# Retention in four-head tiles with scores in eight banks, the shared expert joined with the biases, and the second cross attention's banks

**Profile.** The page is one execution under the profiler, slowest core; times in us unless marked ns, Lnnn a source line. Parts: engine busy times, 40 slices in busy tenths (PEclk is TensorE's granted clock), DMA queues, the critical chain, the costliest instruction groups (busy, mean ns, idle before and its releaser), DMA issues.

```text
span 105.6 us, 2282 instructions; the slowest of 8 cores (103.2 to 105.6 us)
## 1 busy us (share of the span) xinstructions
PE 97.6 (92%) x729; PEld 72.6 (69%) x729; DVE 56.9 (54%) x172; ACT 51.1 (48%) x110; POOL 19.9 (19%) x29
## 2 busy tenths in 40 slices
PE   4969999999999999998999999998999998989990
PEld 1357897787677777748998955985944775664570
DVE  3575352178858574625969752771464496043331
ACT  0504125954694557776775000389810454672080
POOL 0222002820252600269000021000402101302000
PEclk9999999999999999999999999999999999999999
DMA  1999999999999820000000000000000000000000
GB/s 37 128 248 199 254 394 381 328 306 318 317 350 346 323 106 0 0 6 0 0 3 0 6 0 0 0 0 0 0 6 3 0 0 0 6 6 0 0 0 25
DMA packets 2457, 10.81 MB, mean 102 GB/s; under 512 B 276, under 2 KB 1037, under 8 KB 1805
## 3 DMA queue, kind: packets, MB, share of 16 engines
q1 hardware_dynamic: 2013, 9.85, 29.2%
q10 hardware_dynamic: 432, 0.81, 4.1%
HBM read 10.60 MB, written 0.07 MB: 101 GB/s over the span
## 4 chain that ended last, share of the span: by engine, by line
PE 76%; DVE 8%; issue 5%; ACT 4%; DMA 2%; POOLq 1%; DVEq 0%; ACTq 0%
PE psum L328 41%; PE psum L547 5%; PE psum L506 3%; PE psum L492 3%; PE psum L640 3%; PE psum L556 3%; PE psum L346 3%; PE psum L524 3%; DMA x_sb<-x 2%; DVE nmax L897 2%; PE psum L495 2%; PE psum L342 2%; PE psum L707 2%; PE psum L352 1%; PE psum L358 1%
## 5 line engine op out<-in xcount | busy, mean ns | idle before, releaser
L328 PE MATMUL psum<-warm_b 128*128 128x512 bf16 (+1 forms) x71 | 19.4, 408 | 1.7 <-DVE warm_b L794 1.5
L328 PEld LDWEIGHTS psum<-warm_b 128*128 128x128 bf16 x71 | 7.1, 105 | 8.9 <-issue 4.5
L1324 POOL TENSOR_TENSOR rstd<-ag,half_n 128x1 f32<-128x1 f32 x6 | 3.2, 541 | 36.0 <-DVE ag L779 31.8
L1123 ACT ACT_TABLE_LOAD x6 | 7.7, 1283 | 2.6 <-DVE v L808 2.5
L328 PE MATMUL psum<-hT,moe_sb 128*128 128x128 f32 (+1 forms) x68 | 8.4, 278 | 0.0
L1363 POOL TENSOR_TENSOR p_s<-p_c,p_l 128x512 f32<-128x512 f32 x4 | 5.1, 1276 | 16.2 <-ACT p_l L1212 13.9
L328 PEld LDWEIGHTS psum<-hT,moe_sb 128*128 128x128 f32 (+1 forms) x68 | 7.8, 189 | 0.1
L769 DVE TENSOR_TENSOR o_t<-psum,inverse 128x128 f32<-128x128 f32 x12 | 3.0, 287 | 9.0 <-ACT inverse L1224 7.9
L897 DVE TENSOR_REDUCE nmax<-psum 128x4 f32<-128x992 f32 x6 | 7.1, 1186 | 0.5 <-PE psum L475 0.5
L769 DVE TENSOR_TENSOR arena<-psum,rows_sb 128x512 f32<-128x512 f32 (+1 forms) x8 | 4.5, 558 | 4.6 <-PE psum L328 4.5
L328 PEld LDWEIGHTS psum<-hT,xat_sb 128*128 128x128 f32 x48 | 5.5, 192 | 1.2 <-issue 1.2
(11 more groups left out here) (228 smaller groups left out, 203.4 us busy)
## 6 DMA issues: line engine op xcount, KB each, us to landing
ret_sb<-ret SPq DMA_DIRECT2D x1, 2048.0 KB, 27.5
xat_sb<-xat SPq DMA_DIRECT2D x3, 512.0 KB, 10.2
xat_sb<-xat SPq DMA_DIRECT2D x1, 1280.0 KB, 13.6
down_sb<-down SPq DMA_DIRECT2D x1, 1152.0 KB, 22.7
moe_sb<-moe SPq DMA_DIRECT2D x1, 1104.0 KB, 16.2
moe_sb<-moe SPq DMA_DIRECT2D x1, 1024.0 KB, 19.4
rows_sb<-rows SPq DMA_DIRECT2D x1, 632.0 KB, 11.1
xat_sb<-xat ACTq DMA_DIRECT2D x1, 512.0 KB, 7.4
```

The lines of the kernel that those rows point to most:

```text
L328: return mm(out, w, m, start=True, stop=True)
L1123: A(warm[:, at:at + 1], ones_f[0:1, 0:1], func)
L1324: P.tensor_tensor(rstd[:, 0:1], ag[:, 1:2], half_n[:], ALU.pow).then_inc(s["ln_rstd"], 1)
```

**Old kernel.**

| | us |
|---|---|
| time before, median of 3 (106.53 to 107.17) | 107.03 |
| the profiled execution's own time | 107.12 |
| its span, slowest core (3) | 105.6 |
| spans of the other cores | 103.2 to 105.2 |
| TensorE busy in that span | 97.6 (92%) |
| TensorE in the chain that ended last | 76% of the span |
| dummy products (psum<-warm_b) busy | 19.4 |

**Task.**

```python
# mixture: y = sum_e w_e * down_e(silu(gate_e + bg_e) * (up_e + bu_e)) + sum_e w_e * bd_e + shared expert
# retention, 8 heads of 128; rope turns the first 64 of them, in pairs (2n, 2n+1)
Q = _rope(X @ W_Q); K = _rope(X @ W_K); V = X @ W_V
Q, K, V = (silu(Q), silu(K), silu(V))
A = einsum('bhqc,bhkc->bhqk', Q, K) * D          # D: decay, zero above the diagonal
out = (swapaxes(A, -2, -1) @ V).sum(axis=1)      # summed over heads, then a group norm of 16 groups
# cross attention, 8 heads of 64; the keys are 120 rows of context and 128 of x
attn = softmax(concat(q @ k_x.T, q @ k_l.T)); out = (attn @ v) @ Wo
```

**Patch.** Retention: the swapped projections are gone; the rotated parts of q and k are laid out as 32 even columns of four heads in a tile of 128 rows, and 32 odd ones in another, and VectorE turns them with four products and four half-width sums. The scores of a head are one product of 64 rows (kept) and two of 32 rows (turned), each head in a bank of its own; the decay is laid on in three operations. Mixture: gate and up of the shared expert are one product; its hidden rows and the routing weights share one tile (tail), and its down projection and the experts' biases are one product. Cross attention: the last sums come before the first projections; in the second one, the scores of the last unit, its sums, its weighted values and the projection have other banks, so one wait on a normalisation is gone, and the second scores wait for the first maximum only. Three banks of dummy products stand ahead of the mixture where there were eight.

```diff
-DOWN, NDOWN = columns(("bd", D), ("wd_s", D), ("wd", EPAIRS * D))
+DOWN, NDOWN = columns(("rest", D), ("wd", EPAIRS * D))
...
-RET, NRET = columns(("q_swap", 512), ("q_rot", 512), ("q_kept", 512), ("k_swap", 512), ("k_rot", 512), ("k_kept", 512),
-                    ("v", 1024))
+RET, NRET = columns(("q_rot", 512), ("k_rot", 512), ("q_kept", 512), ("k_kept", 512), ("v", 1024))
...
-        r_even, r_odd = ([cut(2 * n + i).rearrange("p (h t) -> p h t", h=4) for i in range(2)] for n in (3, 4))
-        r_heads = (r_even, r_odd)
-        SCORES = (2, 3, 5, 6)
+        r_rot, r_kept = ([cut(2 * n + i).rearrange("p (h t) -> p h t", h=4) for i in range(2)] for n in (3, 4))
+        SCORES = (2, 3, 4, 5, 6, 7, 0, 1)
...
+        def scores_bank(a, u):
+            return 0 if a == 1 and u == 1 else 2 + 2 * (u % 2)
         def sums_in(a, u):
-            return bank(1 if u == UNITS[a] - 1 else 7, 2 * S)
+            last = u == UNITS[a] - 1
+            return bank(((7, 1), (4, 5))[a][last], 2 * S)
         def weighed_in(a, u, i):
-            b = 0 if u == UNITS[a] - 1 and i else 6
+            last = u == UNITS[a] - 1
+            b = ((6, 0), (2, 3))[a][i] if last else 6
             return bank(b)[:, i * S:(i + 1) * S]
+        def projected_in(a):
+            return bank((2, 7)[a], D)
...
-                    n, b = unit_no(a, u), 2 + 2 * (u % 2)
+                    n, b = unit_no(a, u), scores_bank(a, u)
                     pe.wait_ge(s["at_q_out"], group_no(a, min(u, 1)) + 1)
                     pe.wait_ge(s["at_k_out"], group_no(a, min(u, 1)) + 1)
                     if u >= 2:
                         pe.wait_ge(s["at_probs"], n - 1)
                     if a == 1 and u == 1:
-                        pe.wait_ge(s["at_max"], n + 1)
+                        pe.wait_ge(s["at_max"], n)
...
-                    if n:
+                    if n and not (a == 1 and u == 1):
...
-                        last = mm(bank(2, D), o_t[:, p, :], part(w, table, "o", p * D, D), start=(a == 0 and p == 0),
+                        last = mm(projected_in(a), o_t[:, p, :], part(w, table, "o", p * D, D), start=(a == 0 and p == 0),
...
-                if a == 1:
-                    lay(bank(2, D), res[3][:])
-                else:
+                sums(units - 1)
+                if a == 0:
                     pe.wait_ge(s["o0_in"], 16)
                 for u in range(units - 2):
                     project(u)
-                sums(units - 1)
                 weigh(units - 1)
                 project(units - 2)
...
             lay_bias(bank(6, E), "br")
-            keep_warm(4 * BANK, 7)
             pe.wait_ge(s["ln_var"], EXPERTS + 1)
-            keep_warm(4 * BANK, 7)
+            keep_warm(3 * BANK, 7)
...
-                    last = one(bank(b + j % 2, S, slice(0, EI)), part(moe, MOE, name + "_s"), hT[:])
+                    last = one(bank(b + j % 2, S), part(moe, MOE, "wg_s", 0, 2 * EI), hT[:])
...
-            one(bank(0, S, slice(0, 3 * E)), w_3[:], ident_b[:]).then_inc(s["mo_wt"], 1)
+            one(bank(0, S, slice(0, 3 * E)), w_3[:], ident_b[:])
+            tr(bank(0, 2 * S, slice(0, E))[:, S:], w_all[:], ident).then_inc(s["mo_wt"], 1)
...
-            hidden("wu", QUADS)
...
-            mm(bank(7, D), hid_s[:], part(down, DOWN, "wd_s")[0:EI, :], start=False, stop=False, skip_group_check=True)
-            mm(bank(7, D), w_f[:], part(down, DOWN, "bd")[0:3 * E, :], start=False, stop=False, skip_group_check=True)
+            mm(bank(7, D), tail[:], part(down, DOWN, "rest"), start=False, stop=False, skip_group_check=True)
...
-            for kind, first in (("q", 1), ("k", 4)):
-                for b, name in enumerate(("swap", "rot", "kept")):
-                    for p in range(4):
-                        last = one(bank(first + b)[:, p * S:(p + 1) * S], part(ret, RET, f"{kind}_{name}", p * 128, 128),
-                                   hT[:])
-                    last.then_inc(s["re_" + kind], 1)
+            for b, name in ((1, "q_rot"), (6, "k_rot"), (2, "q_kept"), (3, "k_kept")):
+                for p in range(4):
+                    last = one(bank(b)[:, p * S:(p + 1) * S], part(ret, RET, name, p * 128, 128), hT[:])
+                last.then_inc(s["re_" + name], 1)
             one(bank(7), hT[:], part(ret, RET, "v", 0, BANK)).then_inc(s["re_v"], 1)
-            pe.wait_ge(s["re_qrot"], 1)
+            pe.wait_ge(s["re_qrot"], 2)
             one(bank(1), hT[:], part(ret, RET, "v", BANK, BANK)).then_inc(s["re_v"], 1)
-            for i, b in enumerate(SCORES):
-                if i < 2:
-                    pe.wait_ge(s["re_qs"], 3 + i)
-                    pe.wait_ge(s["re_ks"], 3 + i)
-                for p in range(2):
-                    h = 2 * (i // 2) + p
-                    last = one(bank(b)[:, p * S:(p + 1) * S], r_heads[i % 2][0][:, h, :], r_heads[i % 2][1][:, h, :])
+            def head_scores(h, tile, rows_, i, first):
+                return mm(bank(SCORES[h], S), tile[0][rows_, i, :], tile[1][rows_, i, :], start=first,
+                          stop=False, skip_group_check=True)
+            def four_scores(g):
+                for h in range(4 * g, 4 * g + 4):
+                    head_scores(h, r_kept, halves[h % 2], h // 2, True)
+                pe.wait_ge(s["re_qrs"], 1)
+                pe.wait_ge(s["re_krs"], 1)
+                for odd in range(2):
+                    for i in range(4):
+                        last = mm(bank(SCORES[4 * g + i], S), r_rot[0][32 * i:32 * i + 32, 2 * odd + g, :],
+                                  r_rot[1][32 * i:32 * i + 32, 2 * odd + g, :], start=False, stop=(odd == 1),
+                                  skip_group_check=True)
                 last.then_inc(s["re_a"], 1)
+            pe.wait_ge(s["re_qks"], 1)
+            pe.wait_ge(s["re_kks"], 1)
+            four_scores(0)
             pe.wait_ge(s["re_vs"], 2)
-            for i in range(len(SCORES)):
-                pe.wait_ge(s["re_ad"], i + 1)
-                for p in range(2):
-                    h = 2 * (2 * (i // 2) + p) + i % 2
-                    last = mm(bank(0, D), r_a[:, (2 * i + p) * S:(2 * i + p + 1) * S], r_v[:, h * D:(h + 1) * D],
-                              start=(i == 0 and p == 0), stop=(i == len(SCORES) - 1 and p == 1))
+            four_scores(1)
+            for h in range(RH):
+                pe.wait_ge(s["re_ad"], 1 + (h >= 4) + (h >= 6))
+                last = mm(bank(2, D), r_a[:, h * S:(h + 1) * S], r_v[:, h * D:(h + 1) * D], start=(h == 0),
+                          stop=(h == RH - 1))
             last.then_inc(s["re_out"], 1)
...
             turn_h(XATT1, 1)
-            keep_warm(3 * BANK, 7)
+            lay(projected_in(1), res[3][:])
+            keep_warm(BANK, 6)
             cross(1, XATT1)
...
-                if some[0] == 0:
+                if some[0] == 0 and j < QUADS:
...
-                        out, up, b, g = hid_s[:], bank(3 + j % 2, S, slice(0, EI)), vec("bu_s")[0:EI, :], si_s[:]
+                        out, up, b, g = tail[EI:, :], bank(1 + j % 2, S, slice(EI, 128)), vec("bu_s")[EI:, :], si_s[EI:, :]
...
+            V.tensor_scalar(w_all[:], *share_, None, ALU.mult)
...
-            for i, (kind, first) in enumerate((("q", 1), ("k", 4))):
-                for n, (t_, b, name) in enumerate(((t_sin, first, "sinA"), (t_cos, first + 1, "cosA"))):
-                    dve.wait_ge(s["re_" + kind], n + 1)
+            even, odd = slice(0, 2 * S), slice(2 * S, 4 * S)
+            for i, (kind, b) in enumerate((("q", 1), ("k", 6))):
+                dve.wait_ge(s[f"re_{kind}_rot"], 1)
+                for t_, name in ((t_sin, "sinA"), (t_cos, "cosA")):
                     mul(split(t_[i][:], 4), split(bank(b), 4), wide(row(name), 4)).then_inc(s[f"re_{kind}rot"], 1)
                 dve.wait_ge(s[f"re_{kind}rot"], 2)
-                add(t_rot[i][:], t_cos[i][:], t_sin[i][:]).then_inc(s[f"re_{kind}sum"], 1)
-            for i, b in enumerate(SCORES):
-                dve.wait_ge(s["re_a"], i + 1)
-                mul(split(r_a[:, 2 * i * S:2 * (i + 1) * S], 2), split(bank(b, 2 * S), 2), wide(row("decay"), 2))\
-                    .then_inc(s["re_ad"], 1)
+                V.tensor_tensor(t_rot[i][:, even], t_cos[i][:, even], t_sin[i][:, odd], ALU.subtract)
+                add(t_rot[i][:, odd], t_cos[i][:, odd], t_sin[i][:, even]).then_inc(s[f"re_{kind}sum"], 1)
+            for group, first, h, n in ((1, 2, 0, 4), (2, 6, 4, 2), (2, 0, 6, 2)):
+                dve.wait_ge(s["re_a"], group)
+                mul(split(r_a[:, h * S:(h + n) * S], n), split(psum[:, first * BANK:(first + n) * BANK], n)[:, :, 0:S],
+                    wide(row("decay"), n)).then_inc(s["re_ad"], 1)
...
-            A(w_f[:], bank(0, S, slice(0, 3 * E)), ACT.Copy).then_inc(s["mo_wt_out"], 1)
+            A(tail[0:E, :], bank(0, 2 * S, slice(0, E))[:, S:], ACT.Copy).then_inc(s["mo_wt_out"], 1)
...
-            low, high = slice(0, ROT), slice(ROT, 128)
```

(70 more changed lines are left out.)

**Outcome.** New time over old: 0.968, so faster.

The changed kernel takes 103.58 us (103.10 to 103.74, 4 runs) against 107.05 us before: a ratio of 0.968, 95% interval 0.963 to 0.972, so 3.5 us. The forecast was 102.3 us (100.8 to 104.4). Times are medians of all executions, but a ratio leaves out slow ones, those with a die at a lower clock or over 1.5% above the kernel's fastest; where that matters, both times are given.

The account below looks back on a forecast made before the run. TensorE was taken to bound the kernel nearly everywhere (92% busy, 76% of the chain). The terms 0.6 + 0.8 + 0.5 + 1.8 + 1.0 = 4.7 us gave 102.3 us, likely 100.8 to 104.4.

Parts of the forecast that it names:

- The dummy products ahead of the mixture: Ahead of the mixture: three dummy products instead of eight let the transpose follow its input xn, 0.8 us won.
- First cross attention: End of the first cross attention: last sums ahead of eight projection pieces, so the last inverse no longer follows them, 0.6 us.
- Mixture: Mixture: a pair of tail pieces and the shared up projection go, a transpose comes, 0.5 us won.
- the price of the pieces: Mixture: tail pair priced at 0.42 us, the up projection's two pieces at 5.59/48 us, the added transpose at 0.1.
- Retention: Retention: 16 of 48 projection pieces go and the outputs end near 74.7 instead of 76.5, 1.8 us won.
- the last silu: Retention: the turned k is ready near 70.3 and its silu near 71.1.
- the scores behind it: Retention: two score groups behind the turned k's silu take 1.5 to 1.8 us, decay and outputs 1.9.
- Second cross attention: Second cross attention: fewer waits for scores and last weighting, half the projection under the last inverse, 1.0 us together.
- The first part: Second cross attention: second scores no longer wait for the second maximum, only 0.3 us won.
- the 0.7: Second cross attention: last weighting skips the first normalisation's wait, half the projection runs under the last inverse, 0.7 us.
- The strongest danger named: Mixture: fewer dummy products halve the granted clock, costing 6.6 us, time 108.9 us; chance of slower 0.03.

Follow-up runs that it names:

- the first four experiments: Changed kernel: lists shifted, 102.64 us; dummy banks back, 103.80 us. Kernel before: second cross attention's banks and order alone, 106.03 us; new retention alone, 105.89 us.
- the last two experiments: Kernel before with the mixture's part alone, 115.43 us; changed kernel with the joined down product in two, 112.68 us; both on a chip with lowered clocks.

**Why it came out between the forecast and the time before.**

The kernel is 3.5 us faster because TensorE's path got shorter in five stretches, most of all in retention (1.38 us) and the mixture (0.98). The sum of 4.7 us that was forecast had the right places; the time came out within its range, but of the five terms only one, the dummy products, had its size. The largest error was the second cross attention, and the mixture's surplus made up for part of it by luck.

- **The dummy products ahead of the mixture.** Forecast: without five of eight banks the transpose follows its input, 0.8 us. Measured: 0.74 us; they had held back a transpose whose input was ready. With the eight banks put back the stretch is 5.46 us again, without them 4.72. The clock was granted in full in this stretch on the cores compared.
- **First cross attention.** Forecast: with the last sums ahead of the first projections the last inverse no longer follows them, 0.6 us. Measured: 0.36 us; the step held and was too large. Before, the fifth of the last eight projection pieces started 0.42 us after the fourth instead of 0.11, waiting for the last normalisation, and the one behind it lost 0.07 more; after, both of these steps are 0.11 us, so that this wait, some 0.38 us, was all that there was to win. The new order was not tried alone here.
- **Mixture.** Forecast: one pair of tail pieces at 0.42 us and two pieces of the up projection at 0.11 go, a transpose of 0.1 comes, 0.5 us. Measured: 0.98 us. The step that failed is the price of the pieces. The two down products of 64 and 96 rows cost 0.84 us together and the joined one 0.27 (57.86 to 58.13), so that 0.57 went and not 0.42. The four pieces of the shared gate and up, with 64 columns, held TensorE for 0.58 us (56.19 to 56.77), and the pieces next to them stood 0.09 and 0.10 us further from their neighbours than usual; the two joined pieces take 0.22, so that some 0.55 went and not 0.22. The two savings, less 0.11 for the transpose, make 1.0 us, an estimate from the pieces' starts. With the mixture's part alone on the kernel before, the stretch was 15.99 us, 0.97 less. With the joined down product taken in two (64 and 32 rows) the mixture went from 15.98 to 16.66 us. It is the change of form and not the few rows that costs: pieces that follow their like are at most 0.11 us apart, and where height or width changes, two steps in a row are about 0.1 us longer, 0.2 us for a change. From 96 to 128 rows nothing is added. The change of height was tried by a run, that of width is only read from the trace. The Trainium skill, TensorEngine Tiling (Array Packing), Key Properties, has it that "Changing tiling mode (not just tile) drains the TensorE"; the traces agree, with these 0.2 us a change.
- **Retention.** Forecast: the turned k's silu 6.3 us after the first projection, then two score groups in 1.5 to 1.8 us, decay and outputs in 1.9, together 1.8 us less. Measured: 1.38 us, and the same with the new retention alone on the kernel before (its stretch 10.33 us, the kernel 105.89 us, 0.990 of before). Up to the last silu the estimate held: 6.19 us after the first projection. The step that was mis-sized is the scores behind it, which took 2.03 us (69.31 to 71.34): three of the four runs of products lie behind that silu, at 0.65 to 0.73 us each. 16 pieces of 32 rows take as long as 8 of 64 rows; the four row groups do overlap (0.041 us a piece against 0.11 for a full one), but a head now has six pieces where it had two, and each run begins with a change of height: by the pieces' starts some 0.2 us of each run is the change and 0.43 the pieces, so 0.6 of the 2.03 us are changes of height.
- **Second cross attention.** Forecast: 0.3 us because the second scores no longer wait for the second maximum, and 0.7 because the last weighting no longer waits for the first normalisation and half of the projection runs under the last inverse. Measured: 0.26 us, the main miss. The first part came: the first weighting starts 7.23 us into the stretch where it was 7.55. The step that failed is the 0.7, for two reasons. One is a pause in an engine's own instruction list, which the forecast did not know. With eight idle waits more in ScalarE's list and one in VectorE's, and nothing else changed, this stretch went from 12.88 to 12.47 us; with this attention's new banks and order alone on the kernel before it was 12.47 too, and with the new retention alone, which does not touch it, it went from 13.14 to 13.51. So the banks and the order are worth 0.67 us, and 0.41 of it was given back to the pauses. The other reason is what the forecast passed over: the last inverse is written where the first one stands, so it starts only after the first normalisation, some 0.3 us after its logarithm is there, and the first sums still wait for GpSimd's addition, some 0.1 us. These account for the missing 0.3 us by the trace; neither was tried alone.

The measured outcome is thus five gains, 0.36 + 0.74 + 0.98 + 1.38 + 0.26 = 3.72 us, less 0.29 us by which the start of the profiled core happened to be longer: 3.43 of the 3.4 us between the spans. The strongest danger named, a halved clock through fewer dummy products, did not come: the mean granted clock of the eight cores was 0.964 to 1.000 in the kernel after, 0.967 to 1.000 before.

**What to carry to other kernels.**

Cut both traces at the same events and compare stretches before arguing about a whole time: here stretches repeat to 0.02 us, and a change worth 0.7 us, invisible in times, is plain in them. When an engine on the path starts 0.3 to 0.5 us late and no wait explains it, count its instructions: an edit anywhere in the program moves such pauses, and a few idle waits early in the list can move them off the path. Before splitting or joining TensorE products, look at whether their neighbours have the same number of rows and columns; group products of one form.

**What the runs showed of the hardware.**

- VectorE and ScalarE pause for 0.3 to 0.45 us before certain instructions of their lists, whose numbers (waits counted, from 0) are 59 more than a multiple of 64, unless they wait or work there anyway. Seen at ScalarE's 187 (0.34 us) and VectorE's 315 (0.35 to 0.4 us) and 59 (about 0.4 us more than in the kernel before), on every core, and gone from the same code when waits were added early in the list; at 123 and 251 the engines were waiting or working in every trace. In the traces of the two kernels and of the first four experiments, on eight cores each, every operation of these two engines that started over 0.2 us late with its engine free and its last wait over had such a number (24 on each engine, the first 20 instructions left out). The cause is not shown; a fetch of the next 64 instructions would fit. The Trainium skill, Runtime: NRT & Kernel Launch, Instruction fetch mechanics, speaks of 16 KiB blocks of 256 instructions, whose crossing is "mostly hidden"; here the spacing is 64, and the measurement decides.
- fp32 pieces of 128 rows and 128 columns in a row were 0.11 us apart. At a change to or from 64 or 32 rows, or 64 columns, and between the first two pieces behind it, they were mostly 0.20 to 0.21 us apart, so a change costs about 0.2 us; from 96 to 128 rows there was none. Pieces of 64 and 32 rows in a row of their like, over four banks and as many row groups as fit, took 0.08 and 0.04 us each with the change at their start.
- On the chip of the last two experiments, cores with a granted clock of 0.81 in the mixture took 18.45 us for it, with the mixture's part alone on the kernel before, where core 0 at 1.00 took 15.99.
